# Attention stage: the weighted sums move between the two steps of a pair, and VectorE's routing blocks move to other steps

**Profiler page.** The page is one execution under the profiler, slowest core; times in us unless marked ns, Lnnn a source line. Parts: engine busy times, 40 slices in busy tenths (PEclk is TensorE's granted clock), DMA queues, the critical chain, the costliest instruction groups (busy, mean ns, idle before and its releaser), DMA issues. The chain is left out here.

```text
span 2751.8 us, 39023 instructions
## 1 busy us (share of the span) xinstructions
PE 2317.9 (84%) x10629; PEld 1089.3 (40%) x10664; DVE 1810.2 (66%) x4052; ACT 1195.9 (43%) x1683; POOL 1245.5 (45%) x1754
## 2 busy tenths in 40 slices
PE   5899896588888859999999999999999994789981
PEld 5666665244444412233332333333332221455551
DVE  7899998666666557577766666776676743344441
ACT  4332433344444414565555555555555571223330
POOL 2777772244444342334444544334455334455552
PEclk9999998799999978999999999999999996899996
DMA  6433525795000055556654654555456311899997
GB/s 247 134 99 103 160 95 197 216 302 191 0 0 0 0 107 102 106 99 157 152 149 145 168 122 129 144 135 129 112 127 118 76 57 47 230 279 284 286 263 143
DMA packets 255891, 386.00 MB, mean 140 GB/s; under 512 B 36707, under 2 KB 144739, under 8 KB 253712
## 3 DMA queue, kind: packets, MB, share of 16 engines
q1 hardware_dynamic: 205520, 276.78, 38.1%
q0 software_dynamic: 50240, 107.80, 16.1%
HBM read 215.49 MB, written 202.10 MB: 152 GB/s over the span
## 5 line engine op out<-in xcount | busy, mean ns | idle before, releaser
L1403 DVE TENSOR_REDUCE att_mx<-att_pm 128x1 f32<-128x512 f32 x1024 | 650.0, 683 | 338.8 <-PE att_pm L1698 324.1
L1565 ACT ACTIVATE att_pT<-att_pex 128x1024 f32<-128x1024 f32 x512 | 524.4, 1027 | 490.0 <-PE att_pex L1730 490.0
L1698 PE MATMUL att_pm<-att_ks,att_qs 96*128 96x512 bf16 x1024 | 405.8, 397 | 87.9 <-DVE att_mx L1403 60.2
L1730 PE MATMUL att_pex<-att_qs,att_ks 99*128 99x512 bf16 x1024 | 385.2, 383 | 2.6 <-DMA att_qs<-att_mrow 1.3
L448 PE MATMUL ssm_y<-arena 128*128 128x288 f32 x1280 | 325.5, 412 | 37.7 <-POOL arena L390 10.0
L448 PEld LDWEIGHTS ssm_y<-arena 128*128 128x128 f32 x1280 | 240.8, 191 | 122.2 <-POOL arena L391 21.6
L1432 POOL TENSOR_TENSOR att_pad<-att_zero 128x1 f32<-128x1 f32 x128 | 25.1, 196 | 574.1 <-ACT att_on L1515 368.8
L1714 PE MATMUL att_pav<-att_pT,att_va 128*32 128x512 f32 x2048 | 277.7, 615 | 3.4 <-ACT att_pT L1565 1.7
L1698 PEld LDWEIGHTS att_pm<-att_ks,att_qs 96*128 96x128 bf16 x1024 | 99.3, 97 | 433.5 <-DVE att_mx L1403 367.3
L1489 POOL DMA_INDIRECT slot_rows<-att_xr,att_target x192 | 188.7, 983 | 63.2 <-issue 63.2
L891 ACT ACTIVATE ffn_th<-ffn_pg,ffn_cc 128x512 f32<-128x512 f32 x128 | 87.9, 687 | 245.5 <-PE ffn_pv L947 245.5
(11 more groups left out here) (255 smaller groups left out, 3826.2 us busy)
## 6 DMA issues: line engine op xcount, KB each, us to landing
slot_rows<-ffn_blank SPq DMA_DIRECT2D x8, 4616.0 KB, 46.2
moe_xg<-slot_rows SPq DMA_DIRECT2D x64, 577.0 KB, 10.9
qk_parts<-att_prt SPq DMA_DIRECT2D x64, 384.0 KB, 2.5
att_qs<-qk_parts SPq DMA_DIRECT2D x192, 128.0 KB, 4.5
att_ks<-qk_parts SPq DMA_DIRECT2D x192, 128.0 KB, 7.4
ssm_wf<-in_L_ffn_w_gv SPq DMA_DIRECT2D x16, 1024.0 KB, 7.2
weighted<-att_on POOLq DMA_DIRECT2D x64, 256.0 KB, 2.7
moe_wu<-in_L_ffn_w_up SPq DMA_DIRECT2D x64, 256.0 KB, 6.3
```

Of the source, the lines that this page charges most:

```text
L1403: nc.vector.tensor_reduce(mx[:, c:c + 1], pm[c % 2][:, :], AX.X, ALU.max).then_inc(S["mx_out"], 1)
L1565: nc.scalar.activation(pT[:, u % 2, 2 * pair:2 * pair + 2, :], pex[pair][:, :, :], ACT.Exp, scale=SCALE).then_inc(S["ex_out"], 1)
L1698: nc.tensor.matmul(pm[c % 2][:, :], qs[0:KS, s, j, q * P:(q + 1) * P], ks[0:KS, s, j, :], start=True, stop=True).then_inc(S["mx_mm"], 1)
L1730: mm = nc.tensor.matmul(pex[pair][:, k, :], ks[0:KS + PARTS, s, head, (u % 4) * P:(u % 4 + 1) * P], qs[0:KS + PARTS, s, head, :], start=Tr ...
```

**Old kernel.**

| what | value |
|---|---|
| time, median of 3 runs | 2746.53 us (2740.69 to 2756.08) |
| profiled execution | 2753.53 us, span 2751.8 us |
| PE busy, whole span | 2317.9 us (84%) |
| DVE, ACT, POOL busy | 66%, 43%, 45% |
| middle of the attention stage, 1660 to 1820 us: PE, DVE, ACT, POOL busy | 148.70, 109.52, 89.53, 71.35 of 160 us |
| granted TensorE clock there | 1.00 of full speed |

**Reference program.**

```python
x = x + _L0_xattn_ref(ctx, ctx, _layernorm(x), ssm_kernel, D, 8)
x = x + _L0_ffn_ref(_layernorm(x), norm_w, w_gv, w_out)
# third: NUM_FEATURES = 256 (rows of x), 16 heads, sequence 512
q = _split_heads(einsum('bsf,of->bso', q_in, Wq) + bq)   # k, v alike, from ctx
scores = einsum('bhqd,bhkd->bhqk', q, k) / 16
attn = softmax(scores, axis=-1)
out = einsum('bhqk,bhkd->bhqd', attn, v)
x = x + (einsum('bsf,of->bso', out, Wo) + bo).transpose(0, 2, 1)
# fourth, on n = _layernorm(x): the parts that the third stage prepares
shared = silu(g_s) * y_s @ w_shared_down          # y_s, g_s = split(n @ w_shared_up)
scores = sigmoid(n @ w_gate); topk_idx = top_k(scores, 6)
w = scores[topk_idx] / sum(scores[topk_idx])
pos = cumsum(one_hot(flat_e)) - 1; x_disp[flat_e, pos] = n[token_ids]   # pos < 256 only
```

**Modification.** On TensorE the set of weighted sums u - 1 now stands behind the first step of pair u, and the last set of a batch (new entry `l0`) ahead of step 1 of the next batch. ScalarE's copies of finished sums move from behind steps 9, 17, 25 to behind steps 8, 16, 24, and `o3`, `g3` from step 0 to step 1, `d0` from 2 to 3, `t0` from 5 to 6. VectorE's blocks are placed at other steps; `C0` moves to step 31 of the batch before, and the seed of the inverse square root takes one operation fewer.

```diff
@@ -1046,19 +1046,20 @@
 
 
 
-    SIDE = {0: ("o3", "g3", "v0", "C0"), 1: ("a0", "C1"), 2: ("d0", "v1", "C2"), 3: ("a1", "C3"), 4: ("H0", "n0"), 5: ("P0", "h0", "t0"),
-            6: ("q0", "s0", "W0", "W1"), 7: ("Q0", "P1", "P2"), 8: ("q1", "P3"), 9: ("u0", "Q1"), 10: ("k0",), 11: ("r0", "K0"),
-            12: ("k1", "g0"), 13: ("K1",), 14: ("y0", "S0"), 15: ("w0", "S1"), 16: ("y1", "p0", "S2"), 17: ("w1", "S3"),
-            18: ("O0", "p1", "S4"), 19: ("B0", "S5"), 20: ("O1", "N0", "g1"), 21: ("B1",), 22: ("N1",), 23: ("N2",), 24: ("X0",),
-            25: ("T0", "x0"), 26: ("Z0", "X1"), 27: ("z0", "g2"), 28: ("T1", "x1"), 29: ("Z1",), 30: ("z1",), 31: ("E0",)}
-    BATCH = {"o": -1, "g3": -1, "d": -1, "t": -1, "s": -1, "u": -1, "r": -1, "y": -1, "w": -1, "p": -1, "N": -1, "X": -1, "T": -1, "x": -1,
+    SIDE = {0: ("v0", "C1"), 1: ("l0", "o3", "g3", "a0", "C2"), 2: ("v1", "C3"), 3: ("d0", "a1"),
+            4: ("H0", "n0"), 5: ("P0", "h0"), 6: ("q0", "t0"), 7: ("s0", "Q0", "W0"), 8: ("q1", "W1"), 9: ("u0", "Q1", "P1"),
+            10: ("k0", "P2"), 11: ("r0", "K0", "P3"), 12: ("k1", "g0"), 13: ("K1",), 14: ("y0", "S0"), 15: ("w0", "S1"),
+            16: ("y1", "p0", "S2"), 17: ("w1", "S3"), 18: ("O0", "p1", "S4"), 19: ("N0", "S5"), 20: ("B0", "g1"), 21: ("O1", "N1"),
+            22: ("B1",), 23: ("N2",), 24: ("X0",), 25: ("T0", "x0"), 26: ("Z0", "X1"), 27: ("z0", "g2"), 28: ("T1", "x1"), 29: ("Z1",),
+            30: ("z1", "E0"), 31: ("C0",)}
+    BATCH = {"l": -1, "o": -1, "C0": -1, "g3": -1, "d": -1, "t": -1, "s": -1, "u": -1, "r": -1, "y": -1, "w": -1, "p": -1, "N": -1, "X": -1, "T": -1, "x": -1,
              "Z": -1, "z": -1, "E": -1, "C": -2, "H": -2, "h": -2, "P": -2, "W": -2, "S": -2, "O": -2, "B": -2,
              "g": 0, "v": 1, "a": 1, "n": 2, "q": 2, "k": 2, "Q": 2, "K": 2}
-    ENDING = ("-1 o3", "-1 g3", "-2 C0", "-2 C1", "-1 d0", "-2 C2", "-2 C3", "-2 H0", "-2 P0", "-2 h0", "-1 t0", "-1 s0", "-2 W0", "-2 W1",
+    ENDING = ("-1 l0", "-1 o3", "-1 g3", "-2 C1", "-1 d0", "-2 C2", "-2 C3", "-2 H0", "-2 P0", "-2 h0", "-1 t0", "-1 s0", "-2 W0", "-2 W1",
               "-2 P1", "-2 P2", "-2 P3", "-1 u0", "-2 O0", "-2 B0", "-2 O1", "-2 B1", "-1 r0", "-2 S0", "-2 S1", "-2 S2", "-2 S3", "-2 S4",
               "-2 S5", "-1 y0", "-1 w0", "-1 p0", "-1 y1", "-1 w1", "-1 p1", "-1 N0", "-1 N1", "-1 N2", "-1 X0", "-1 T0", "-1 x0", "-1 Z0",
-              "-1 z0", "-1 X1", "-1 T1", "-1 x1", "-1 Z1", "-1 z1", "-1 E0")
-    LAST = ("C0", "C1", "C2", "C3", "H0", "h0", "P0", "W0", "W1", "P1", "P2", "P3", "S0", "S1", "S2", "O0", "B0", "S3", "S4", "S5", "O1", "B1")
+              "-1 z0", "-1 X1", "-1 T1", "-1 x1", "-1 Z1", "-1 z1", "-1 E0", "-1 C0")
+    LAST = ("C1", "C2", "C3", "H0", "W0", "W1", "P0", "h0", "P1", "P2", "P3", "S0", "S1", "S2", "O0", "B0", "S3", "S4", "S5", "O1", "B1")
     RING = 1
     DX = H1 * L // P
     PASS = 16 * NG // RING
@@ -1269,7 +1270,7 @@
         def _(dve):
             mc, fc, bc = Chain(dve, S["mchain"]), Chain(dve, S["front"]), Chain(dve, S["back"])
             v = nc.vector
-            FRONT, BACK = 14, 14
+            FRONT, BACK = 13, 14
 
             def carry():
 
@@ -1287,8 +1288,7 @@
                     fc.step(ins)
                     fc.step(v.tensor_scalar(ve[:, :], mv[:, :, 1], EPS, None, ALU.add))
                     fc.step(v.tensor_copy(it[:, :], ve[:, :].bitcast(I32)))
-                    fc.step(v.tensor_scalar(it[:, :], it[:, :], -0.5, float(0x5f3759df), ALU.mult, ALU.add))
-                    fc.step(v.tensor_copy(ri[:, :], it[:, :]))
+                    fc.step(v.tensor_scalar(ri[:, :], it[:, :], -0.5, float(0x5f3759df), ALU.mult, ALU.add))
                     return
                 y = ri[:, :].bitcast(F32) if j == 1 else rs[:, :]
                 for i in range(2 if j == 1 else 1):
@@ -1307,6 +1307,7 @@
                     bc.step(v.tensor_scalar(zu[:, :, 0:E1], zu[:, :, 0:E1], 1.0, None, ALU.add))
                     v.reciprocal(sc[:, :, 0:E1], zu[:, :, 0:E1]).then_inc(S["s_done"], 1)
                 elif j == 1:
+                    bc.base, bc.n = BACK * r, 1
                     dve.wait_ge(S["s_done"], r + 1)
                     carry()
                     for i in range(CT):
@@ -1563,8 +1564,8 @@
                 if pair == 0:
                     act.wait_ge(S["pT_free"], U * b + u + 1)
                 nc.scalar.activation(pT[:, u % 2, 2 * pair:2 * pair + 2, :], pex[pair][:, :, :], ACT.Exp, scale=SCALE).then_inc(S["ex_out"], 1)
-                if n in (9, 17, 25):
-                    o_out(b, (n - 9) // 8)
+                if n in (8, 16, 24):
+                    o_out(b, n // 8 - 1)
 
             def shown(b):
                 act.wait_ge(S["mt_mm"], b + 1)
@@ -1638,6 +1639,9 @@
                         pe.wait_ge(S["zu_out"], CT * (b - 1))
 
             def task(b, s, kind, j):
+                if kind == "l":
+                    av(b, s, U - 1)
+                    return
                 if kind not in "vqkyHOTZ":
                     return
                 misc_free(b, kind, j)
@@ -1732,10 +1736,8 @@
                 mm.then_inc(S["ex_mm"], 1)
                 if n == TURN and b_more(b):
                     turned(b + 1)
-                if pair == 1 and u > 0:
+                if pair == 0 and u > 0:
                     av(b, s, u - 1)
-                if n == STEPS - 1:
-                    av(b, s, u)
 
             def turned(b):
                 pe.wait_ge(S["mp_done"], b + 1)
```

**Forecast.** TensorE was taken to set the attention stage's pace; 9.2 - 1.8 - 2.5 - 0.5, about 4.4 us a batch, times 14 to 15 batches gives 63 us. Forecast 2684 us, range 2635 to 2738.

**After the run.** The edit cost 1.2% of the run time.

The changed kernel takes 2777.7 us (median of 4 runs, 2773.28 to 2799.6) against 2746.84 us for the kernel before beside it: ratio 1.0118, 95% interval 1.0063 to 1.0173. It is 1.2% slower; faster by 2.3% was forecast.

The account below looks back on a forecast made before the run.

Parts of the forecast that it names:

- pauses between score chunks: TensorE, attention stage: third and fourth chunks start late, 0.44 us a pair, about 12 of 16 pairs, 5.3 us a batch.
- TensorE behind VectorE's maxima, with what later denominators cost: Attention stage: TensorE idles 3.9 us a batch behind VectorE's maxima; about 2.5 us is lost to denominators starting later.
- With the sums between the steps VectorE drains meanwhile: Weighted sums (1.06 us) between a pair's two steps let VectorE work off its maxima, removing TensorE's pauses, 5.3 us.
- the four pairs with query and key projections: The next projection needs ScalarE's eviction, one exponential after the first step, wherever the sums stand: about 1.8 us stays.
- VectorE's waits, 3.9 us a batch, are open, and later denominators cost 2.5 of it: TensorE's 3.9 us behind maxima is recoverable; `o3` starting about 3 us later delays VectorE's reciprocal, losing about 2.5 us.
- The slower outcome: Later denominators stop VectorE's queue and all maxima, rescaled outputs come late: 6 us more a batch, about 2770 us.
- What is saved on TensorE comes off the batch: TensorE sets the attention stage's pace, so its net saving, about 4.4 us a batch, shortens the time by 63 us.
- one operation: The one operation removed from VectorE is 0.2 us and off the path.

**Why the prediction was wrong.**

**The main cause.** ScalarE's copy of the third group of sums moved from behind step 25 to behind step 24, and with it ahead of the copy of the transposed rows that TensorE's routing matmul needs. The copy of sums waits for the store of the sums before, which GpSimd issues only behind its twelve scatters: at 1424.74 us in the batch looked at, landed at 1432.77. ScalarE takes its list in order, so TensorE stood for 28.7 us in 12 batches where it had stood for nothing. With the three copies put back behind steps 9, 17 and 25 and all else left changed, the kernel took 0.9931 of the time of the kernel before instead of 1.0118. With the copies left and the store issued ahead of six scatters it took 0.9952. Either cure alone takes the whole loss away, and a little more. Two kernels that differed in the place of the copies alone and ran on one chip (both with the reciprocal of the denominators at step 8) took 2800.2 and 2741.85 us.

The forecast was a gain of 4.4 us a batch; the profiles show a loss of 1.6. By terms (us a batch, gained +, lost -; measured over twelve batches or 1220 to 2180 us):

| term | forecast | measured |
|---|---|---|
| pauses between score chunks | +3.0 | +3.4 |
| TensorE behind VectorE's maxima, with what later denominators cost | +1.4 | +1.2 |
| routing matmul behind ScalarE's copy | none | -2.4 |
| the same matmuls at the lower clock | none | -0.7 |
| other new waits of TensorE | none | -2.8 |
| not resolved | | -0.3 |
| sum | +4.4 | -1.6 |

**The copies of the sums were left out of the sum.** That is the step that failed. The diff moved the first three a step ahead and the last a step back, and the prediction followed only the last one, `o3`, and put nothing for the others. To see it, the place of the third in ScalarE's list had to be laid beside the scatters in GpSimd's. In the kernel before, this copy already waited up to 2.1 us for its store, 5.0 us in three waits: the slack was nearly used up, and the change put a wait of TensorE behind it.

**"With the sums between the steps VectorE drains meanwhile": right, and in size.** The forecast was 5.3 us of pauses a batch, of which 1.8 (the four pairs with query and key projections) and 0.5 would stay, so 3.0 saved. The pauses added up to 62.9 us over twelve batches of the kernel before, 5.2 us a batch, and to 21.6 us in the changed kernel: 3.4 saved. What stayed lay elsewhere than forecast, 0.4 us a batch in the four pairs named and the rest mostly in the second half of the batch.

**"VectorE's waits, 3.9 us a batch, are open, and later denominators cost 2.5 of it": about right in sum, in part by luck.** Behind the maxima TensorE waited 32.4 us instead of 46.8, 1.2 us a batch less. But that held only while it stood behind the routing matmul, and VectorE caught up. In the two cured kernels it waited 44.2 and 42.1 us, so only 0.2 to 0.4 us a batch less, and VectorE's wait for the denominators grew from 20.7 us not to 34.3 but to 53.6 and 47.8, by 2.3 to 2.8 us a batch: the 2.5 us of the forecast, once TensorE does come sooner. With the copies put back and the reciprocal later TensorE's wait behind the maxima fell to 14.6 us, so most of it hangs on the denominators. (Two readings in the prediction are off and change nothing in its sum: TensorE's idle time was 69.1 us of the 960, not 61, and VectorE's wait for the denominators 1.7 us a batch, the 2.1 being the mean of its ten waits.)

**The slower outcome that the prediction did name, about 2770 us, was built on the denominators.** It came near the time (2777.7) and not to the cause: that is luck. With the reciprocal moved later, so that VectorE's wait fell to 1.1 us, the kernel took 1.0108, as slow as the changed one, and TensorE's wait for the routing matmul rose from 28.7 to 51.4 us. That run does not measure what the denominators cost by themselves, since in it GpSimd's store came later too (15.0 us after the copy that fills it instead of 12.3).

**"What is saved on TensorE comes off the batch": wrong as well, and it would have failed without the copies.** With the sums alone moved in the kernel before, no copy and no block moved, 40.3 us of pauses went in twelve batches, 39.2 us of idle time came, and the time stayed (0.9993, 0.9968 to 1.0019). When the reciprocal was then moved later as well, VectorE's wait went, TensorE waited for ScalarE and the DMAs behind it, and the time stayed again (0.9989). TensorE had been read as setting the pace. But the store of a group of sums, the denominators, the row of maxima and the projection parts run on other queues, and a TensorE that comes earlier meets them: with the sums alone moved, ScalarE waited for the store nine times (9.5 us) instead of three. The forecast took off the meetings it saw, not those that arise. The complete change with either cure was worth 0.5 to 0.7%, not the 2.3% of the forecast.

**The clock** added to it. In the changed kernel the granted clock of 1340 to 1500 us was 0.94 against 0.99 before, and eight matmuls of the routing behind a wait of 4.82 us took 4.36 us instead of 2.42, at the lower of the two levels. The Trainium skill, TensorE: Matmul & The Clock Gate, section What's actually happening, says that an idle TensorE falls to 1.2 GHz and a busy one is given 2.4 GHz; the trace agrees, with scores 0.42 us apart behind a wait and 0.22 elsewhere. It is not what the cure gave back as a whole: with the copies put back no routing matmul ran slow, but the granted clock over twelve batches was 0.98 as in the changed kernel.

**The blocks of VectorE** were not reckoned with, but for one operation, and no run moves them alone. With the store issued early the complete change took 0.9952, the sums alone 0.9993; those intervals touch. With the copies put back it took 0.9931 (up to 0.9953), with the reciprocal at step 8 as well 0.9903; both intervals lie below that of the sums alone (from 0.9968), so something in the rest of the change is worth a little, and which part was not tried.

**What to carry to other kernels.**

When an item moves by one place in an engine's list, look at what it waits for and at what now stands behind it: here a copy that waited harmlessly for a store was put ahead of one that TensorE needed, and a queue that is taken in order passed the wait on. Before a gain on the busiest engine is taken off the time, list the transfers that it will meet earlier and the slack of each; a small wait that costs nothing yet, like the 5.0 us in three waits here, says that the slack is used up. And when a wait is taken away by doing the work later, look at who takes its result: with the later reciprocal a store on GpSimd came later against the copies too. The Trainium skill, Perfetto Trace Analysis, section Tensor Engine Instruction, calls the queues of ScalarE, VectorE and GpSimd strictly first in, first out; the trace agrees, with the copy of `xT` at 1433.25 behind the waiting copy at 1432.77.

**What the runs showed of the hardware.**

The same 256 KB store, issued by GpSimd four times a batch, landed after different times according to its place. In the kernel before the medians were 2.7, 5.1, 2.3 and 3.9 us for the first to the last group, in the changed kernel 2.7, 5.7, 2.3 and 6.8. The second is issued right behind the twelve scatters (which land 7.0 us after issue in the kernel before) and took up to 8.0 us. But the last took a median of 6.8 us in the changed kernel with no scatter ahead of it, so slow landing is not particular to the scatters. What each store meets was not tried by itself. The twelve scatters occupy 15.2 us of GpSimd's own list, 0.97 us each with 0.30 us between them (1409.41 to 1424.57 us), and this is how far a store behind them is put off.
